# The order of the stack transfers and the second pair's loads on the sync queue of a window attention kernel

### What is the reference?

```python
def _L0_conv_ref(x, w_qkv, pos_emb, w_out, b_out):   # x: (16, 56, 56, 384), 7x7 windows, 12 heads of 32
    x = jnp.roll(x, shift=(-DISP, -DISP), axis=(1, 2))            # DISP = 3
    qkv = x @ w_qkv.T
    q, k, v = jnp.split(qkv, 3, axis=-1)
    ...
    q, k, v = (win(q), win(k), win(v))                            # (B, HEADS, 64 windows, 49, 32)
    dots = jnp.einsum('bhwid,bhwjd->bhwij', q, k) * scale
    dots = dots + pos_emb[rel[:, :, 0], rel[:, :, 1]]
    ...
    dots = dots + jnp.asarray(mask)
    attn = jax.nn.softmax(dots, axis=-1)
    out = jnp.einsum('bhwij,bhwjd->bhwid', attn, v)
    ...
    out = out @ w_out.T + b_out
    return jnp.roll(out, shift=(DISP, DISP), axis=(1, 2))

x = x + _L0_conv_ref(_gn(x), w_qkv, pos_emb, w_out, b_out)        # _gn: group norm, 32 groups
```

### What does the change do?

In a row's second step (p = 1) the SP queue held the store and then the load of x, and the third step began with the stack transfers. Now the stack transfers, with their two waits, stand in the second step between the store and the load. All else keeps its order.

```diff
                 for k in range(8):
                     odd, p, t = k // 4, k % 4, 8 * n + k
-                    if p == 2 and not (tk.last and odd):
-                        stack_row(1 - odd, unit_count(tk, 4 * odd + 1, "k", 2), 8 * n + 4 * odd)
                     if k == 5 and tk.measures:
 
                         reach(s_bn, SLABS + 1 + n)
@@
                     if not (tk.first and k < 3):
                         store(t - 3, tk, k - 3)
+                    if p == 1 and not (tk.last and odd):
+                        stack_row(1 - odd, unit_count(tk, 4 * odd + 1, "k", 2), 8 * n + 4 * odd)
                     if not (tk.last and k + LEAD >= 8):
                         reload(tk if k + LEAD < 8 else ahead(tk), (k + LEAD) % 8)
```

### What does the profiler show before the change?

The page is one execution under the profiler, slowest core; times in us unless marked ns, Lnnn a source line. Parts: engine busy times, 40 slices in busy tenths (PEclk is TensorE's granted clock), DMA queues, the critical chain, the costliest instruction groups (busy, mean ns, idle before and its releaser), DMA issues.

```text
span 4299.6 us, 166334 instructions
## 1 busy us (share of the span) xinstructions
PE 4151.4 (97%) x65384; PEld 2982.5 (69%) x65384; DVE 3717.4 (86%) x9283; ACT 2271.7 (53%) x4225; POOL 2223.2 (52%) x1933
## 2 busy tenths in 40 slices
PE   3999999999999999999999999999999999999998
PEld 1677767777777767777677677777777777776776
DVE  5888888888888888888888888888888888888887
ACT  0555555555555555555555555555555555555554
POOL 1555555555555555555455555555555555555554
PEclk9999999999999999999999999999999999999999
DMA  4445444444444444444444444444534444444442
GB/s 125 102 111 126 106 112 117 110 114 112 113 118 106 115 120 103 113 125 106 112 116 112 113 113 111 120 110 108 123 101 113 125 105 112 117 111 113 102 105 62
DMA packets 231108, 479.07 MB, mean 111 GB/s; under 512 B 39009, under 2 KB 140898, under 8 KB 222818
## 3 DMA queue, kind: packets, MB, share of 16 engines
q1 hardware_dynamic: 230338, 468.43, 43.1%
HBM read 159.99 MB, written 77.07 MB: 55 GB/s over the span
## 4 chain that ended last, share of the span: by engine, by line
PE 65%; SPq 12%; DVE 10%; DMA 6%; ACT 4%; issue 4%; POOL 0%; DVEq 0%; ACTq 0%; POOLq 0%
PE ps_pj L1102 22%; PE ps_post L1198 12%; PE ps_pj L1098 9%; SPq L466 8%; DMA stack<-qk 6%; PE ps_post L1189 4%; PE ps_sa L1136 3%; PE ps_st L1166 3%; PE ps_pv L1182 3%; PE ps_pv L1181 2%; PE ps_pv L1180 2%; PE ps_st L1136 2%; ACT ph L681 2%; PE ps_pj L1086 2%; SPq L401 2%
## 5 line engine op out<-in xcount | busy, mean ns | idle before, releaser
L575 POOL TENSOR_TENSOR rb<-tq,cst 128x588 bf16<-128x588 bf16 x512 | 606.4, 1184 | 1698.7 <-ACT tq L668 1698.7
L607 ACT ACTIVATE qk<-ps_pj 128x392 f16<-128x392 f32 x768 | 381.9, 497 | 953.9 <-PE ps_pj L1102 947.8
L681 ACT ACTIVATE ph<-ps_st,sc 64x588 f16<-64x588 f32 x1024 | 772.2, 754 | 6.5
L1102 PE MATMUL ps_pj<-xh,wh 128*128 128x392 f16 x2304 | 765.9, 332 | 6.9 <-POOL xl L539 4.1
L1102 PE MATMUL ps_pj<-xh,wl 128*128 128x392 f16 x2304 | 765.0, 332 | 0.0
L1102 PE MATMUL ps_pj<-xl,wh 128*128 128x392 f16 x2304 | 764.8, 332 | 0.0
L878 DVE TENSOR_TENSOR qk<-ps_pj,qk 128x392 f16<-128x392 f32 x768 | 433.1, 564 | 383.7 <-ACT qk L607 377.6
L561 POOL TENSOR_TENSOR pl<-pf,ph 64x588 f16<-64x588 f32 x512 | 650.3, 1270 | 149.6 <-POOL rb L575 133.7
L547 POOL TENSOR_TENSOR xb<-xs,bout 98x384 f32<-98x384 f32 x512 | 513.8, 1004 | 107.9 <-DMA out<-xb 85.6
L966 DVE TENSOR_TENSOR pl<-pf,ph 64x588 f16<-64x588 f32 x512 | 529.0, 1033 | 0.1
L1180 PE MATMUL ps_pv<-vh,ph 128*128 128x33 f16 x6144 | 516.3, 177 | 1.6 <-DVE pl L966 1.6
(11 more groups left out here) (107 smaller groups left out, 8887.3 us busy)
## 6 DMA issues: line engine op xcount, KB each, us to landing
stack<-qk SPq DMA_DIRECT2D x1536, 147.0 KB
sx<-in_x SPq DMA_DIRECT2D x66, 1176.0 KB
xs<-in_x SPq DMA_DIRECT2D x384, 84.0 KB
out<-xb SPq DMA_DIRECT2D x384, 84.0 KB
xs<-in_x SPq DMA_DIRECT2D x384, 63.0 KB
out<-xb SPq DMA_DIRECT2D x384, 63.0 KB
xs<-in_x SPq DMA_DIRECT2D x128, 66.0 KB
out<-xb SPq DMA_DIRECT2D x128, 66.0 KB
```

Source lines behind the costliest of these rows:

```text
L575: nc.gpsimd.tensor_tensor(rb[:, :, :, :], tq[:, :, :].unsqueeze(2).broadcast_to([128, 2, HH, N]), const_of("own_head").unsqueeze(1).unsque ...
L681: e = nc.scalar.activation(ph[rows, :, w * PAD:w * PAD + N].rearrange("p (a h) n -> p a h n", a=2), ps_st[rows, :, 0:HH * N].rearrange("p ...
L1102: m = mm(ps_pj[bank][:, 0:RT].rearrange("p (w n) -> p w n", w=NW), wa[:, c, o:o + 128], xa[:, b, c, :, 0:N], **on)
```

### How long did it take before?

| what | before |
|---|---|
| time, median of 3 runs | 4302.84 us (4302.73 to 4304.71) |
| profiled execution: time / span | 4301.36 us / 4299.6 us |
| busy TensorE (PE) / VectorE (DVE) | 4151.4 us (97%) / 3717.4 us (86%) |
| busy ScalarE (ACT) / GpSimd (POOL) | 2271.7 us (53%) / 2223.2 us (52%) |
| granted TensorE clock | 0.999 |
| hardware DMA queue | 468.43 MB, 43.1% of the DMA engines' time |
| chain that ended last | PE 65%, SPq 12%, DVE 10%, DMA 6%, ACT 4%, issue 4% |
| of it SP L466 (stack issues) / DMA stack<-qk | 8% / 6% |

### What was predicted before the run?

The prediction took TensorE, busy for 97% of the span, as the bound, so only its waits could be given back. It summed 4302.8 - 17 (stack waits) + 2 (maxima) to about 4288 us, range 4276 to 4301.

### Did it help?

New time over old: 0.9954, so close to no change.

| | before | after |
|---|---|---|
| time, median of 5 runs each on one chip | 4302.84 us (4300.35 to 4309.22) | 4283.56 us (4282.67 to 4285.51) |
| ratio, 95% interval | | 0.9954 (0.9941 to 0.9967) |
| span of the profiled execution | 4299.6 us | 4283.7 us |

The change made the kernel faster by 19.3 us in the medians and by 15.9 us between the two profiled executions. Every engine executes the same instructions in the same order, but for the sync queue, on which the stack and the second pair's loads have changed places.

What follows compares the result with a forecast made beforehand.

Steps and rivals of the forecast that it cites:

- The bound of the gain: At the first scores of a row: all gain is part of TensorE's 20.8 us of waits for the stacks.
- About 17 us back at TensorE: At a row's first scores: an earlier stack returns about 17 us of TensorE's 20.8 us of waits.
- the longest of the 40 waits: TensorE's longest wait for the stack, 3.4 us, would only be halved; the mean wait is 0.52 us.
- The lead: On the sync queue: swapped with the second pair's loads, the stack can start 1.71 us earlier in each row.
- The 2 us taken off for VectorE's maxima: Earlier scores meet VectorE's maxima, which already hold TensorE for 27.6 us, more often: about 2 us lost.
- The danger that was named: Stack waits for k's low part, delaying x by some 0.1 us in 128 rows: about 4316 us; slower, chance 0.07.

Runs made afterwards that it cites:

- the second pair of traces: The kernel before and the changed kernel, both unaltered, run again on one chip beside a third kernel: 4302.37 us before, 4284.27 us changed (ratio 0.9960).

### Why was the prediction right, and where its steps were off?

The forecast was 4288 us within 4276 to 4301; measured were 4283.56 us against 4302.84 us before, and 4284.27 against 4302.37 us on another chip. The main cause is the one that was named: TensorE, busy for 97% of the span, waited for the stack at the first scores of a row, and this wait is nearly gone: it fell from 20.8 to 3.4 us, by 17.4 us, between two profiled executions whose spans differ by 15.9 us. The medians differ by 19.3 us; the executions of the kernel before alone scatter from 4300.35 to 4309.22 us.

- **The bound of the gain held.** The prediction let the change give back no more than TensorE's own wait for the stack, 20.8 us, and did not go by the share of the sync queue and the transfers in the chain that ended last, 18% of the span or some 770 us. The chain passed through them because TensorE came to the scores just as the stack landed (half of the landings were less than 0.05 us ahead of the first score); taking them out of it gave back the waits and no more.
- **About 17 us back at TensorE: right, at 17.4 us, but not in the way it was put.** The prediction held that the longest of the 40 waits, 3.4 us, would only be halved. It was a single wait in the first row of the loop, which the change does not reach, and it stands unchanged; all of the others went. That the total still came out is partly luck. The 40 waits should have been read as 39 short ones, of (20.8 - 3.4) / 39 = 0.45 us, and one of another kind.
- **The lead was larger than 1.71 us.** The prediction had the stack start 1.71 us earlier, by the issue of the two loads alone. The stack begins 1.61 us earlier, and lands 2.31 us earlier, since the 147 KB of the loads no longer stand ahead of it: from its start to its last landing it takes 11.40 us, 12.11 before. With one transfer of 147 KB put ahead of it again this rose by 0.62 us over the run with a small transfer in its place. The Trainium skill says in "DMA: Bandwidth & Descriptors", section "Queues, rings and completion order", that on each DMA engine the descriptors of a queue are consumed in ring order. The 0.62 us here agree with it.
- **The 2 us taken off for VectorE's maxima did not come.** The prediction held that scores which start earlier would meet the maxima of the softmax more often; TensorE's waits for them went from 27.6 to 25.8 us, and from 27.8 to 27.1 us in the second pair of traces. This step was wrong. A loss of its size came from elsewhere: TensorE was busy 2.8 us longer in both pairs (4151.4 to 4154.2 us), of which 2.6 us in the last 50 us of the run, where its granted clock was 0.88 against 0.95 before (0.85 against 0.95 in the second pair). That the two nearly cancel is luck.
- **The danger that was named, a stack that waits for k and holds up the loads of x, did not show.** No wait of TensorE for x appears after the change, and GpSimd's waits for the stores, each of which must land before the next residual goes into its buffer, rose from 85.6 to 95.7 us (83.0 to 108.5 us in the second pair). The stack waits for the low part of k in a few rows: 7 waits of the queue behind the prologue (from 300 us on), 3.1 us in all.

That the wait is the cause, and not the change of order as such, is shown by putting it back. With ten of the twelve transfers ahead of the loads and two behind them, all else in place, TensorE waited 8.6 us for the stack and the kernel took 4292.32 us, 8.0 us more than the changed kernel on the same chip; of the 8.9 us between the two spans 5.2 us are this wait. With six small transfers ahead of the stack, which start it 3.6 us later, it waited 100.7 us and took 4391.35 us, beside 4297.01 us for the kernel before.

The other half of the reason is that the change put nothing else back. Behind the two swapped blocks the queue goes on at the same place as before: the next store begins 10.7 us (median) after the first score of its step in both kernels. Three transfers of 128 bytes in each row, put behind the loads where they do not touch the stack, cost the whole gain: 4299.12 us, beside 4297.98 us for the kernel before, with the stack in time (one wait, 3.4 us), but 39.5 us of waits for the maxima and 427.4 us of GpSimd's waits for stores. In that trace nine steps in which GpSimd's late residual ran beside VectorE's short operations for the maxima make 7.2 of the 13.7 us by which the waits for the maxima grew. So the queue's own time counts behind the stack as well.

What stays open: why the clock was at its lower level for longer at the end of the run after the change, and by which path late stores make the other half of the longer waits for the maxima.

### What carries over to other kernels?

Where a busy engine waits for the last of a bundle of transfers, put the bundle on its queue at the first place where its data is ready, and let transfers with slack follow; what this can give is the engine's own wait for that bundle, not the bundle's share in the critical chain. Count the lead as the issue time of what stood ahead plus the time in which its bytes move (here 1.6 and 0.7 us), and look at the single longest wait apart from the rest. A swap was better here than an insertion, since each issue delays all that is behind it on the same queue.

### What did the runs show of the hardware that was not expected?

An issue on the sync queue does not cost the same for all transfers: a median of 0.60 us for a stack transfer over 32 partitions (147 KB), 0.76 us for a load of x (56 or 42 partitions for most, up to 84 KB), 0.82 us for a load of 147 KB over 98 partitions, and 0.42 us for 128 bytes over 16 partitions. So bytes alone do not set it: two transfers of 147 KB took 0.60 and 0.82 us. A 1.4 us block of three such issues in each of 127 rows, with 49 KB in the whole run, cost the kernel about as much as the change had given.

VectorE's three short operations for the maxima take 0.18 us each, and in the trace of the kernel before none of the 1372 that ran with GpSimd idle took more than 0.19 us. The 164 that ran beside GpSimd's residual took 0.39 us on the mean and up to 1.00 us.

Twelve transfers of 147 KB, the first of which is issued at 0, land at 11.4 us, though the last is issued at 7.8 us; the DMA engines are near full load meanwhile. In the DMA view of a stretch of 16 us from the start of the store (40 slices of 0.4 us, tenths of the 16 engines' time), after the change:

```profile
DMA  2001221998897988989899999949721224323030
```

and before it:

```profile
DMA  1002221211298899898899999798999984323422
```

The block of sevens to nines (with one four after the change) is the stack: 22 slices, from 2.8 us on after the change and from 4.4 us on before it. It is as long in both rows and 1.6 us earlier in the one after. So while a stack moves, the DMA engines themselves are nearly full.
